# A recommender tower on one core: gathers of the first pass tied to TensorE's progress, and one-hot tables loaded through other buffers

**Profiler page.** How to read it: one execution, slowest core, us unless ns; L and a number is a source line. 1 busy time by engine, 2 the same in 40 slices (tenths; PEclk the granted TensorE clock), 3 DMA queues, 4 the chain that set the end, 5 groups by cost and what they waited for, 6 DMA issues and landing times.

```text
span 508.8 us, 15251 instructions
## 1 busy us (share of the span) xinstructions
PE 381.5 (75%) x6472; PEld 358.5 (70%) x6472; DVE 246.4 (48%) x307; ACT 146.6 (29%) x302; POOL 247.9 (49%) x264
## 2 busy tenths in 40 slices
PE   0455128588697798789869789696969698798986
PEld 0444127487587788679759779696949697798986
DVE  3664028256325554435825463454643472457432
ACT  2362003141323313232323312332313312242430
POOL 5847750055563665355652566265653655364000
PEclk9977656788799987897998998797978889799999
DMA  8995210112221222221211222121311222111000
GB/s 205 246 277 157 73 46 30 49 29 82 59 66 57 67 78 63 62 58 57 80 55 52 63 82 63 52 67 58 84 52 41 63 77 69 31 46 36 0 1 1
DMA packets 20606, 36.04 MB, mean 71 GB/s; under 512 B 7698, under 2 KB 9490, under 8 KB 20596
## 3 DMA queue, kind: packets, MB, share of 16 engines
q1 hardware_dynamic: 12260, 18.84, 13.4%
q0 software_dynamic: 8192, 16.79, 12.2%
q10 hardware_dynamic: 144, 0.26, 0.4%
HBM read 35.87 MB, written 0.01 MB: 71 GB/s over the span
## 4 chain that ended last, share of the span: by engine, by line
PE 64%; issue 16%; another core or an unknown queue 6%; DVE 4%; DMA 4%; ACT 2%; SPq 1%; POOL 1%; DVEq 0%; ACTq 0%
PE oh_ps L622 31%; PE work_ps L651 10%; PE work_ps L698 8%; PE work_ps L712 6%; PE tr_ps L632 5%; DVE onehot L478 2%; DMA emb_t<-table 2%; PE work_ps L663 2%; DMA emb<-table,ids_sb 2%; SPq L227 1%; POOL emb L286 1%; ACT emb_t L342 1%; PE work_ps L680 1%; ACT emb_t L358 1%
## 5 line engine op out<-in xcount | busy, mean ns | idle before, releaser
L286 POOL DMA_INDIRECT emb<-table,ids_sb x256 | 247.0, 965 | 220.4 <-issue 90.2
L478 DVE TENSOR_TENSOR onehot<-ids_b,rows_ps 125x1024 fp32r<-125x1024 int32 (+1 forms) x160 | 191.1, 1240 | 78.1 <-PE oh_ps L622 43.2
L622 PE MATMUL oh_ps<-onehot,hi 125*128 125x256 f32 x656 | 184.7, 313 | 49.0 <-issue 33.4
L622 PE MATMUL oh_ps<-onehot,lo 125*128 125x256 f32 x656 | 176.7, 301 | 3.7 <-issue 3.5
L622 PEld LDWEIGHTS oh_ps<-onehot,hi 125*128 125x128 f32 x656 | 137.6, 210 | 56.1 <-issue 36.4
L622 PEld LDWEIGHTS oh_ps<-onehot,lo 125*128 125x128 f32 x656 | 137.6, 210 | 5.7 <-issue 5.7
L342 ACT ACTIVATE emb_t<-oh_ps 128x256 f32<-128x256 f32 x80 | 50.2, 636 | 181.6 <-PE oh_ps L622 94.5
L651 PE MATMUL work_ps<-emb_t 128*32 128x26 f32 x4096 | 52.0, 210 | 27.6 <-issue 23.6
L651 PEld LDWEIGHTS work_ps<-emb_t 128*32 128x32 f32 x4096 | 48.3, 129 | 31.9 <-issue 31.8
L632 PE MATMUL tr_ps<-ident,emb 128*128 128x128 f32 x256 | 40.0, 302 | 16.4 <-DMA emb<-table,ids_sb 8.7
L518 DVE SCALAR_TENSOR_TENSOR top_in<-work_ps,top_in 128x512 fp32r<-128x512 f32 x16 | 11.0, 689 | 74.5 <-ACT top_in L385 54.6
(11 more groups left out here) (49 smaller groups left out, 213.5 us busy)
## 6 DMA issues: line engine op xcount, KB each, us to landing
ids_b<-ids_t SPq DMA_DIRECT2D x39, 256.0 KB
emb<-table,ids_sb POOLq DMA_INDIRECT x256
emb_t<-table SPq DMA_DIRECT2D x7, 448.0 KB
dense_sb<-dense_t SPq DMA_DIRECT2D x8, 128.0 KB
emb<-table SPq DMA_DIRECT2D x2, 448.0 KB
gram<-w SPq DMA_DIRECT2D x1, 768.0 KB
pairs<-table SPq DMA_DIRECT2D x1, 560.0 KB
pairs<-w SPq DMA_DIRECT2D x1, 512.0 KB
```

The costliest lines, as they stand in the source:

```text
L286: pool.indirect_dma_start(emb[:, i, s, :], None, tables[t], bass.IndirectOffsetOnAxis(ap=ids_sb[:, i, t:t + 1], axis=0),).then_inc(gathere ...
L478: dve.tensor_tensor(onehot[:, n % ONEHOT_BUFFERS, 0:h, :], ids_b[0:CHUNK_ROWS, u, :].unsqueeze(1).to_broadcast([CHUNK_ROWS, h, PAIR]), row ...
L622: mm = pe.matmul(oh_ps[u % 2][:, 0, :], part[:, CHUNK_BASE[u] + chunk, :], onehot[:, (HALVES * u + s) % ONEHOT_BUFFERS, c, :], start=chunk ...
```

**Timings so far.**

| what | before |
|---|---|
| median of three runs | 512.2 us (503.1 to 512.89) |
| profiled execution, its own time | 510.6 us |
| its span in the profile | 508.8 us |
| TensorE busy | 381.5 us (75%) |
| GpSimd busy | 247.9 us (49%) |
| VectorE busy | 246.4 us (48%) |
| ScalarE busy | 146.6 us (29%) |
| chain that ended last: TensorE / issue / unknown queue | 64% / 16% / 6% |
| TensorE busy in 40 to 60 us, 60 to 80 us | 6.21 us, 4.01 us |
| TensorE busy in 140 to 190 us | 42.61 us of 50 |

**Task.**

```python
e = jnp.stack([tbl_0[ids[:, 0]], ..., tbl_25[ids[:, 25]]], axis=1)
combined = jnp.concatenate([dense_output[:, None, :], e], axis=1)
interactions = jnp.einsum('bfd,bgd->bfg', combined, combined)
iu, ju = jnp.triu_indices(27, k=1)
z = jnp.concatenate([dense_output, interactions[:, iu, ju]], axis=1)
h = jnp.concatenate([z, dense_output], axis=1)
h = jnp.maximum(h @ W_top1 + b_top1, 0.0)
h = jnp.maximum(h @ W_top2 + b_top2, 0.0)
y = h @ W_top3
```

**Modification.** Five of the ten one-hot tables keep homes of their own (two in `emb`, three in `emb_t`); the other five go through two buffers in turn, so the loads of the last three wait until a table before them is split. The load of `w1`, which uses one of the two buffers, comes after all tables. In the first pass the gathers of tile 1 wait for units 2, 3, 5 and 6, and those of the second pass's tile 0 for units 7 and 8, all transposes, and unit 9. In later passes the first group of tile 1 starts at the third quarter of the Gram in place of the fourth. TensorE drops three waits ahead of the Gram and some in the first units and transposes, and ScalarE and VectorE give the starting counts in TensorE's place. ScalarE and VectorE do the splits of the weights in another order.

```diff
-IN_EMB_T = 7
+IN_EMB, IN_EMB_T = 2, 3
+OWN_HOMES = IN_EMB + IN_EMB_T
...
-        homes = [emb_t[:, :, :, :].rearrange("p t s f -> p (t s f)")[:, k * whole:(k + 1) * whole] for k in range(IN_EMB_T)]
-        homes += [emb[:, 1, :, :].rearrange("p s d -> p (s d)")[:, k * whole:(k + 1) * whole] for k in range(2)]
-        homes.append(pairs_row)
+        homes = [emb[:, 1, :, :].rearrange("p s d -> p (s d)")[:, k * whole:(k + 1) * whole] for k in range(IN_EMB)]
+        homes += [emb_t[:, :, :, :].rearrange("p t s f -> p (t s f)")[:, k * whole:(k + 1) * whole] for k in range(IN_EMB_T)]
+        homes += [(gram_row, pairs_row)[k % 2] for k in range(ONE - OWN_HOMES)]
...
             for u in range(ONE):
+                if u >= OWN_HOMES + 2:
+
+                    sp.wait_ge(lo_made, u - 1)
                 load_table(u)
...
-            load_dense(0)
-            sp.dma_start(w1_raw, w1[D:D + 3 * P, :].rearrange("(k p) n -> p k n", p=P)).then_inc(w1_ready, 16)
...
             sp.wait_ge(lo_made, ONE)
+            sp.dma_start(w1_raw, w1[D:D + 3 * P, :].rearrange("(k p) n -> p k n", p=P)).then_inc(w1_ready, 16)
...
-            for i in range(2):
-                pool.wait_ge(ids_ready[i], 16)
-                for g in range(NG):
-                    if i == 1 and g % 2 == 0:
-
-                        pool.wait_ge(lo_made, IN_EMB_T + g // 2 + 1)
-                        pool.sem_inc(gather_begun, 1)
-                    gather(i, g)
+            def after_unit(b, u):
+                pool.wait_ge(onehot_used, b * UNIT_HALVES + HALVES * (u + 1))
...
                 if (i, g) == (1, 0):
-                    pool.wait_ge(gram_ready, b * 4)
+                    pool.wait_ge(gram_ready, b * 4 - 1)
...
+            pool.wait_ge(ids_ready[0], 16)
+            for g in range(NG):
+                gather(0, g)
+            pool.wait_ge(ids_ready[1], 16)
+            for g in range(NG):
+                if g == 0:
+                    pool.wait_ge(lo_made, IN_EMB)
+                after_unit(0, (2, 3, 5, 6)[g])
+                pool.sem_inc(gather_begun, 1)
+                gather(1, g)
             pool.wait_ge(ids_ready[0], 32)
             for g in range(NG):
-                pool.wait_ge(transposed, g + 1)
+                if g == 2:
+                    pool.wait_ge(transposed, 2 * NG)
+                else:
+                    after_unit(0, {0: 7, 1: 8, 3: 9}[g])
                 pool.sem_inc(gather_begun, 1)
                 gather(0, g)
...
-            for u in range(IN_EMB_T):
+            for u in range(OWN_HOMES):
                 table_hi(u)
-            act.wait_ge(lo_made, IN_EMB_T)
+            act.wait_ge(lo_made, OWN_HOMES)
             for u in range(ONE):
-                if u + IN_EMB_T < ONE:
-                    table_hi(u + IN_EMB_T)
                 take_onehot(0, u)
+                if 1 <= u and u - 1 + OWN_HOMES < ONE:
+                    table_hi(u - 1 + OWN_HOMES)
...
-                if u == 3:
-                    act.wait_ge(w1_ready, 16)
-                    act.activation(w1_sb[0][:, 0:3, :], w1_raw, ACT.Copy).then_inc(w_hi_made, 1)
...
                 if u == 8:
+                    act.wait_ge(w1_ready, 16)
+                    act.activation(w1_sb[0][:, 0:3, :], w1_raw, ACT.Copy).then_inc(w_hi_made, 1)
                     take_slots(0, 1, 2)
                     take_slots(0, 1, 3)
...
-                if u - 2 + IN_EMB_T < ONE:
-                    table_lo(u - 2 + IN_EMB_T)
+                if 3 <= u and u - 3 + OWN_HOMES < ONE:
+                    table_lo(u - 3 + OWN_HOMES)
...
             def unit(b, u):
-                pe.wait_ge(onehot_moved, b * ONE + (u - 1 + AHEAD))
+                if u > 1:
+                    pe.wait_ge(onehot_moved, b * ONE + (u - 1 + AHEAD))
...
-                pe.wait_ge(slots_moved, b * (2 * NG) + (n - 1 + AHEAD))
+                if g > 1:
+                    pe.wait_ge(slots_moved, b * (2 * NG) + (n - 1 + AHEAD))
...
                 if (i, u) == (0, 0):
                     pe.wait_ge(onehot_moved, b * ONE + (ONE + AHEAD))
-                    pe.wait_ge(dense_put, b + 1)
-                    pe.wait_ge(slots_moved, b * (2 * NG) + (2 * NG + AHEAD))
-
-                    pe.wait_ge(pairs_lo_made, b * 2 + (AHEAD - 1))
```

More of the change, by code:

```diff
@@ L237, in _ @@
             for u in range(ONE):
+                if u >= OWN_HOMES + 2:
+                    sp.wait_ge(lo_made, u - 1)
                 load_table(u)
-                if u == 3:
+                if u == 2:
                     load_ids(1, 1)
@@ L242, in _ @@
                     spread_ids(0, (u + 1) // 2)
-            load_dense(0)
-            sp.dma_start(w1_raw, w1[D:D + 3 * P, :].rearrange("(k p) n -> p k n", p=P)).then_inc(w1_ready, 16)
-            sp.dma_start(w1_dense, w1[0:D, :]).then_inc(w1_dense_ready, 16)
-            sp.dma_start(w1_twice[:, :], w1[D + 3 * P:D + 3 * P + D, :]).then_inc(w1_dense_ready, 16)
+                if u + 1 == OWN_HOMES + 2:
+                    load_dense(0)
+                    sp.dma_start(w1_dense, w1[0:D, :]).then_inc(w1_dense_ready, 16)
+                    sp.dma_start(w1_twice[:, :], w1[D + 3 * P:D + 3 * P + D, :]).then_inc(w1_dense_ready, 16)
             sp.dma_start(b2_sb[:, :], b2.rearrange("(a n) -> a n", a=1).to_broadcast([P, H2])).then_inc(vectors_ready, 16)
@@ L309, in released @@
                 else:
-                    unit = {(1, 1): 1, (1, 3): 4, (0, 0): 5, (0, 1): 7, (0, 3): 9}[i, g]
-                    pool.wait_ge(onehot_used, b * UNIT_HALVES + HALVES * (unit + 1))
+                    after_unit(b, {(1, 1): 1, (1, 3): 4, (0, 0): 5, (0, 1): 7, (0, 3): 9}[i, g])
                 if (i, g) == (0, 0):
@@ L332, in _ @@
         def _(act):
+            act.sem_inc(onehot_moved, AHEAD)
+            act.sem_inc(slots_moved, AHEAD)
+            act.sem_inc(pairs_act, AHEAD)
             act.dma_start(ids_b[:, 0:2, :], ids_t[0:1, 0:2, :].to_broadcast([P, 2, PAIR])).then_inc(ids_b_ready[0], 16)
@@ L400, in _ @@
                     take_slots(0, 0, 3)
-                if u == 3:
-                    act.wait_ge(w1_ready, 16)
-                    act.activation(w1_sb[0][:, 0:3, :], w1_raw, ACT.Copy).then_inc(w_hi_made, 1)
-                if u == 7:
+                if u == 5:
                     act.wait_ge(pads_made, 1)
@@ L407, in _ @@
                     dense_hi(0)
+                if u == 6:
+                    act.wait_ge(w1_summed, 1)
+                    act.activation(w1_sb[0][:, 3, :], w1_dense, ACT.Copy).then_inc(w_hi_made, 1)
+                if u == 7:
                     take_slots(0, 1, 0)
@@ L410, in _ @@
                 if u == 8:
+                    act.wait_ge(w1_ready, 16)
+                    act.activation(w1_sb[0][:, 0:3, :], w1_raw, ACT.Copy).then_inc(w_hi_made, 1)
                     take_slots(0, 1, 2)
                     take_slots(0, 1, 3)
[L414 to L419, removed]
+            act.wait_ge(w_lo_made, 2)
+            take_gram(0, 0, 0)
             act.wait_ge(w2_ready, 16)
             act.activation(w2_sb[0][:, :, :], w2_raw, ACT.Copy).then_inc(w_hi_made, 1)
+            take_gram(0, 0, 1)
+            take_gram(0, 1, 0)
+            take_gram(0, 1, 1)
             act.wait_ge(columns_made, 2)
@@ L463, in _ @@
         def _(dve):
+            dve.sem_inc(h1_lo_made, 2 * AHEAD)
+            dve.sem_inc(pairs_lo_made, AHEAD)
+            dve.sem_inc(h2_biased, 1)
             dve.wait_ge(consts_made, len(row_i) + 1)
@@ L544, in _ @@
                 first_onehot(u)
-                if u - 2 + IN_EMB_T < ONE:
-                    table_lo(u - 2 + IN_EMB_T)
-                if u == 6:
-                    dve.wait_ge(w_hi_made, 1)
[L549 to L552, removed]
+                if 3 <= u and u - 3 + OWN_HOMES < ONE:
+                    table_lo(u - 3 + OWN_HOMES)
+                if u == 5:
+                    dve.memset(emb_t[:, :, :, SLOTS:SPAN], 0.0).then_inc(pads_made, 1)
+                    dve.wait_ge(w1_dense_ready, 2 * 16)
+                    dve.tensor_tensor(w1_dense, w1_dense, w1_twice[:, :], ALU.add).then_inc(w1_summed, 1)
+                if u == 8:
+                    dense_lo(0)
+                    dve.wait_ge(w_hi_made, 1)
+                    dve.wait_ge(w1_summed, 1)
+                    dve.tensor_tensor(w1_sb[1][:, 3, :], w1_dense, w1_sb[0][:, 3, :].bitcast(f32), ALU.subtract)\
+                       .then_inc(w_lo_made, 1)
+            dve.wait_ge(w_hi_made, 2)
+            dve.tensor_tensor(w1_sb[1][:, 0:3, :], w1_raw, w1_sb[0][:, 0:3, :].bitcast(f32), ALU.subtract)\
+               .then_inc(w_lo_made, 1)
             make_table(1, 0)
-            dve.wait_ge(w1_dense_ready, 2 * 16)
-            dve.tensor_tensor(w1_dense, w1_dense, w1_twice[:, :], ALU.add).then_inc(w1_summed, 1)
             make_table(1, 1)
[L557 to L561, removed]
             dve.wait_ge(w_hi_made, 3)
```

**Predicted.** TensorE was taken to bound the kernel, standing still in the first pass while GpSimd issues gathers. The terms, 512.2 - 13 - 3 + 1 - 3, gave about 494 us, range 481 to 509.

**After the run.** Change in run time: +2.4%.

The changed kernel takes 523.3 us (median of 10 runs, 516.5 to 530.9) against 512.6 us for the kernel before (10 runs). The ratio is 1.024, with a 95% interval of 1.015 to 1.033: slower, by 1.5 to 3.3%, where 494 us (481 to 509) was forecast. Ratios in this document leave disturbed runs of both kernels out, so they are not the quotients of the medians.

The account below looks back on a forecast made before the run.

Parts of the forecast that it names:

- the first pass's stalls: First pass, TensorE standing still 25.5 us while gathers are issued; 12 to 15 us expected back, 13 in the sum.
- an earlier first one-hot product: First pass, ScalarE takes it after five tables instead of seven, some 5 us earlier; net gain 2 to 4 us.
- the reused tables: First pass, three reused tables and the later weight load: cost 0 to 3 us, as ScalarE and VectorE are idle there.
- later rounds: Six rounds, earlier gather start and fewer waits: about 1 us saved or lost in each; 3 us saved was taken.
- the ties to TensorE's progress: First pass, each group of four gathers tied to TensorE's progress: stalls last 5 to 10 us instead of 25.5.
- the strongest case against the forecast: From unit 5, six groups back to back for 30 us, TensorE stalls as before, later rounds lose: 515 us; slower 0.05.
- about 90 was forecast: End of the first pass, expected at about 90 us where it was 104.75 us before.
- the terms of the first pass: First pass: 13 us from stalls and 3 from the earlier one-hot product gained, 1 lost for reused tables and weight load.
- a price that the forecast had named: First pass, transposes waiting for gathered rows give back part of some 5 us, leaving 2 to 4 us.
- The reading of the stall: First pass, TensorE not getting its next instructions while gathers are issued, one every 1.24 us.
- the stall of 21.10 us: First pass, between 44.5 and 73.5 us: larger of two TensorE "issue" waits, ending as the last gather ends.
- The stall at 122.91 us: Kernel before, a stall ending at 129.23 us, just after a run of gathers (129.01 us).

**Why the prediction was wrong.**

**The main cause.** The first group of gathers of the later passes was moved from the fourth to the third quarter of the Gram, so that its four gathers are issued while the Gram's last quarter is at work; TensorE is slowed by them, and in the profiles this cost 21.3 us over seven changes of pass. Undoing that one line takes the changed kernel from 1.024 of the kernel before to 0.9915 (523.3 and 500.9 us), and the line alone in the kernel before takes that one to 1.057 (537.8 us). With the early wait kept, but the gathers held back by 0.8 us, so that they start after the last quarter in six of the seven changes, the ratio is 1.002 (505.3 us).

**The step that failed.** The forecast summed 13 us from the first pass's stalls, 3 from an earlier first one-hot product, 1 lost in the reused tables, and 3 saved in later rounds. It said of the later rounds that the earlier start "may save about 1 us in each of six rounds, or lose as much where gathers now lie over the Gram", and took the gain. Both the sign and the size were wrong. Six of the seven changes of pass lost 2.3 to 6.4 us each, and only the one whose gathers started after the fourth quarter lost nothing. The trace of the kernel before held the number to ask for. In its later passes (140 to 460 us) the Gram's matmuls started 12 ns apart in the mean outside runs of gathers, and 60 ns apart within them; the larger one-hot products started 150 and 134 ns apart, so they were no slower under gathers. A quarter of the Gram is 128 matmuls: 48 ns more for each is some 6 us, an estimate for a quarter that lies wholly under gathers. The step took the damage of gathers for something that waiting on TensorE's progress avoids; but a wait only sets where a group starts, and this one set it on the Gram.

**The first pass gained less than forecast, and not by the step named.** The forecast had the ties to TensorE's progress limit a stall to one or two groups of gathers. They did not part the groups: GpSimd issued all eight groups, those of tile 1 and of the second pass's tile 0, from 35.09 to 80.45 us without a break (33.25 to 73.60 us before), as the strongest case against the forecast had it, though with a smaller price. Up to the third quarter of the first Gram 11.1 us were gained, and with the later passes' wait for the fourth quarter put back the last quarter was taken at 92.8 us, where about 90 was forecast. That this came near the forecast is in part luck, as the ties are not shown to be what gained it; and with that wait put back the whole kernel was only some 4 us faster than the one before, where the terms of the first pass add up to 15. The first one-hot product came at 24.2 us (forecast: some 5 us before 30.4). ScalarE waited 2.74 and 2.19 us for two of the reused tables, but VectorE, which works on them next, had no gap over 0.3 us from 35.8 to 55 us, so no loss from them is to be seen. TensorE waited 7.12 us, until 59.99 us, for gathered rows, a price that the forecast had named. Two things kept the gain from being larger: TensorE waited 5.56 us ahead of the Gram, until ScalarE had taken unit 9 at 72.31 us, and the first quarter of the Gram lay under the gathers. TensorE's timeline of the changed kernel there:

```profile
72.97 0.93 PE L662 MATMUL work_ps<-emb_t 128*32 128x26 f32 x32 [5.56 <-issue]
74.43 0.20 PE L662 MATMUL work_ps<-emb_t 128*32 128x26 f32 x1 [0.53 <-issue]
76.53 0.20 PE L662 MATMUL work_ps<-emb_t 128*32 128x26 f32 x1 [1.90 <-issue]
77.93 0.25 PE L662 MATMUL work_ps<-emb_t 128*32 128x26 f32 x1 [1.20 <-issue]
...
82.83 0.20 PE L662 MATMUL work_ps<-emb_t 128*32 128x26 f32 x1 [1.19 <-issue]
83.53 3.52 PE L662 MATMUL work_ps<-emb_t 128*32 128x26 f32 x243 [0.50 <-issue]
```

From 74 to 83.5 us TensorE issued one matmul in 0.7 to 2.1 us; from there, 243 in 3.52 us. The slow stretch ends 3 us after the last gather's issue at 80.45 us.

**The reading of the stall.** The forecast put the stalls down to TensorE not getting its next instructions while gathers are issued. The rows of the kernel before show another chain for the stall of 21.10 us. TensorE's unit 6 may start only when ScalarE has taken the product of unit 4. Unit 4's last matmul, ScalarE's next two takes (units 3 and 4), and the first matmul of unit 6:

```profile
42.47 0.28 PE L622 MATMUL oh_ps<-onehot,lo 125*128 125x256 f32 x1
```

```profile
48.21 0.61 ACT L342 ACTIVATE emb_t<-oh_ps 128x256 f32<-128x256 f32 x1 [8.60 <-remote]
72.77 0.62 ACT L342 ACTIVATE emb_t<-oh_ps 128x256 f32<-128x256 f32 x1 [22.67 <-remote]
```

```profile
73.52 0.58 PE L622 MATMUL oh_ps<-onehot,hi 125*128 125x256 f32 x1 [21.10 <-issue]
```

Unit 4 is recorded as done at 42.75 us; ScalarE, which waits there for TensorE's signal alone, takes its product 30 us later, and TensorE goes on 0.13 us after ScalarE's end. So TensorE waited, by way of ScalarE, for the late signal of its own unit. The stall at 122.91 us ends in the same way: ScalarE takes a product at 129.24 us that is recorded as done at 125.12 us. From 57 to 83 us the DMA queues that carry instructions moved nothing. Nor did they in the window from 140 to 460 us of the changed kernel, which holds five and a half passes with the later losses (queue: packets, MB, share of 16 engines):

```profile
q0 software_dynamic: 5458, 11.22, 13.0%
q1 hardware_dynamic: 5904, 7.48, 8.2%
```

The Trainium skill (Runtime: NRT & Kernel Launch, section Instruction fetch mechanics) says that an engine gets further instructions over a DMA queue of its own, in blocks. By that rule a fetch held up by gathers would show an instruction packet near the end of the stall and near each loss; the trace shows none in these two windows, as far as it records them. Between 83 and 105 us of the kernel before such packets do move, five of 16 KB, and there the first Gram has gaps of 1.97, 2.63 and 1.68 us while no gather is issued; whether those gaps are fetches was not tried.

What the rows show is that TensorE's late signals and the slow Gram come while gathers are issued. Not every stretch under gathers is slow: units 3 to 8 of the changed kernel's first pass ran under them from 34 to 53 us, and ScalarE took five of the six 0.04 us after their recorded end. Why the signals come late, and which part of the chip gathers and TensorE share, was not tried and stays open.

**What to carry to other kernels.**

Indirect DMAs that GpSimd issues are not free for TensorE where it works off many small matmuls (here 12 ns apart without gathers, 60 ns under them): look at what TensorE does in the 5 us after each point that releases a group, and put the groups under larger matmuls, and where no other engine needs TensorE's signal soon. The kernel before does so: its units 0 and 1 ran on under the same group (unit 1 starts 4.2 to 4.7 us after the third quarter, the first change of pass aside). A release point that is earlier by one step is not a safe improvement; here 1.1 us of head start cost some 3 us at each change of pass. When a change has several parts, undo them one at a time: here one line hid the gain of the others.

**What the runs showed of the hardware that was not expected.**

TensorE's signals also come late under gathers. In the kernel before, on the three of its semaphores whose updates the trace holds without gaps (64 updates), the 45 that fall outside gathers came at a median of 17 ns after the recorded end of the matmul; the 19 that fall within one, or up to 0.3 us after it, came at a median of 1.28 us and up to 9.88 us. ScalarE's and VectorE's own updates, where the trace holds them without gaps, came 8 to 10 ns after their ends in either case, though only six of them fell within gathers. In the second pass of the changed kernel TensorE recorded the last four matmuls of the Gram at 153.90 us:

```profile
149.20 4.31 PE L662 MATMUL work_ps<-emb_t 128*32 128x26 f32 x466 [1.15 <-issue]
153.90 0.26 PE L662 MATMUL work_ps<-emb_t 128*32 128x26 f32 x4 [0.39 <-issue]
154.38 0.38 PE L636 MATMUL oh_ps<-onehot,hi 125*128 125x256 f32 x1 [0.22 <-issue]
```

TensorE went on with the next pass at 154.38 us, while ScalarE took that quarter only at 159.10 us, with "remote" as its releaser. So an idle time that the profile puts down to "remote" can be a signal of TensorE that came late, and so can one put down to "issue": the stall of 21.10 us in the kernel before hung on such a signal, 30 us after the recorded end. The Trainium skill (Perfetto Trace Analysis, section Tensor Engine Instruction) says that the recorded end of a matmul is computed and not observed, and that the signal follows when PSUM has acknowledged the data. By that, the matmuls themselves may have ended late; the trace agrees that the recorded end and the signal part, by up to 9.88 us, but can't tell which of the two was late.
